# A two-layer transformer in one kernel: eight weight buffers filled four tiles ahead in the expert stages, and the second expert matrix read in place through a register's address

### What is the reference?

```python
def _L0_ffn_ref(x, g1, be1, mix_w, mix_b, g2, be2, router_w, w1, b1, w2, b2):   # D=128, F=512, E=8
    ...
    topw, topi = jax.lax.top_k(probs, TOP_K)
    combine = jnp.sum(jax.nn.one_hot(topi, E, dtype=flat.dtype) * topw[..., None], axis=1)
    h = jax.nn.silu(jnp.einsum('td,edf->tef', flat, w1) + b1)
    y = jnp.einsum('tef,efd->ted', h, w2) + b2
    out = jnp.einsum('te,ted->td', combine, y)
    return res + out.reshape(B, S, D)

def _L1_ffn_ref(h, gate_w, w1, b1, w2, b2):                                     # D=128, F=256, E=14
    ...
    hh = jnp.einsum('nd,edf->nef', x, w1) + b1
    hh = jax.nn.gelu(hh, approximate=False)
    all_out = jnp.einsum('nef,efd->ned', hh, w2) + b2
    ...
    moe_out = w[:, 0:1] * out0 + w[:, 1:2] * out1

x = x + _layernorm(_L0_attn_ref(_layernorm(x), ...))
x = x + _layernorm(_L0_ffn_ref(_layernorm(x), ...))
x = x + _layernorm(_L1_attn_ref(_layernorm(x), ...))
x = x + _layernorm(_L1_ffn_ref(_layernorm(x), ...))
```

### What was edited?

The second matrix moves to the end of each expert's row of `weights` and is left out of the copies. TensorE reads the tile's expert from the table into a register, once in each step, and takes the second matrix from `weights` at an address made with that register. There are eight tile buffers in place of four, and VectorE and ScalarE copy four tiles ahead in place of two, waiting for the tile four before, as they did, by the new distance; GpSimd still copies three tiles ahead and waits for an older tile. A copy is then 645 elements for each partition instead of 1157 (VectorE, layer 0), 133 instead of 645 (ScalarE, layer 0) and 387 instead of 643 (both, layer 1).

```diff
-        self.b1, self.b2, self.number = F + R.chunks * C, F + R.chunks * (C + 1), F + R.chunks * (C + 1) + C
-        self.weights = sb("weights", [P, n, self.number + 1])
-        self.w1, self.tail = self.weights[:, :, 0:F], self.weights[:, :, F:self.number]
-        self.tile = sb("tile", [P, 4, self.number + 1])
+        self.b1, self.b2, self.number = F, F + R.chunks, F + R.chunks + C
+        self.w2 = self.number + 1
+        self.weights = sb("weights", [P, n, self.w2 + R.chunks * C])
+        self.w1 = self.weights[:, :, 0:F]
+        self.tile = sb("tile", [P, 8, self.number + 1])
...
 def experts_tensor(pe, nc, R, X, W):
+    pe.wait_ge(*R.weights_there)
...
         if is_slot(R, s - 1):
             i = (k - 1) % 2
-            pe.wait_ge(*copied(X, k - 1, i4))
+            e = expert_of(pe, R, s - 1)
             pe.wait_ge(X.hidden_ready, c)
...
             for f in range(R.chunks):
                 last = mm(W.m_ps[:, i, 0:C], X.hidden[:, (k - 1) % 4, f * P:(f + 1) * P],
-                          X.tile[:, (k - 1) % 4, F + f * C:F + (f + 1) * C],
+                          X.weights[:, bass.ds(e, 1), X.w2 + f * C:X.w2 + (f + 1) * C].rearrange("p a f -> p (a f)"),
                           start=(f == 0), stop=(f == R.chunks - 1))
...
 def experts_scalar(act, nc, R, X, W):
-        if is_slot(R, s + 2) and k % 2 == 1:
-            e = expert_of(act, R, s + 2)
-            if begun(c - 1):
-                act.wait_ge(X.out_ready, c - 1)
+        if is_slot(R, s + 4) and k % 2 == 1:
+            e = expert_of(act, R, s + 4)
+            if begun(c - 3):
+                act.wait_ge(X.out_ready, c - 3)
                 act.sem_inc(W.passed, 1)
             first = R.width if R.layer == 0 else 0
-            nc.scalar.activation(X.tile[:, (k + 2) % 4, first:], X.weights[:, bass.ds(e, 1), first:]
+            nc.scalar.activation(X.tile[:, (k + 4) % 8, first:], X.weights[:, bass.ds(e, 1), first:X.w2]
                                  .rearrange("p a f -> p (a f)"), ACT.Copy).then_inc(X.copied[1], 1)
...
 def experts_vector(dve, nc, R, X, W):
-            if k % 2 == 0:
-                e = expert_of(dve, R, s + 2)
-                if begun(c - 1):
-                    dve.wait_ge(X.out_ready, c - 1)
-                v.tensor_copy(X.tile[:, (k + 2) % 4, :], X.weights[:, bass.ds(e, 1), :]
-                              .rearrange("p a f -> p (a f)")).then_inc(X.copied[0], 1)
+        if is_slot(R, s + 4) and k % 2 == 0:
+            e = expert_of(dve, R, s + 4)
+            if begun(c - 3):
+                dve.wait_ge(X.out_ready, c - 3)
+            v.tensor_copy(X.tile[:, (k + 4) % 8, :], X.weights[:, bass.ds(e, 1), 0:X.w2]
+                          .rearrange("p a f -> p (a f)")).then_inc(X.copied[0], 1)
...
 def experts_gpsimd(pool, nc, R, X, W):
-            if begun(c):
-                pool.wait_ge(X.up_full, c)
+            if begun(c - 4):
+                pool.wait_ge(X.up_full, c - 4)
                 pool.sem_inc(W.passed, 1)
-            nc.gpsimd.tensor_copy(X.tile[:, (k + 3) % 4, 0:R.width], X.weights[:, bass.ds(e, 1), 0:R.width]
+            nc.gpsimd.tensor_copy(X.tile[:, (k + 3) % 8, 0:R.width], X.weights[:, bass.ds(e, 1), 0:R.width]
                                   .rearrange("p a f -> p (a f)")).then_inc(X.w1_copied, 1)
```

More of the change, by code:

```diff
@@ L1339, in experts_tensor @@
     turned = [W.o_ps, W.misc]
-    F = R.width
+    pe.wait_ge(*R.weights_there)
     def body(s, k, i4):
@@ L1356, in body @@
             for f in range(R.chunks):
-                last = mm(W.s_ps[:, i, f * P:(f + 1) * P], X.tile[:, (k + 1) % 4, f * P:(f + 1) * P],
+                last = mm(W.s_ps[:, i, f * P:(f + 1) * P], X.tile[:, (k + 1) % 8, f * P:(f + 1) * P],
                           X.rows_t[:, i, :], start=True, stop=True)
@@ L1390, in body @@
                 last = nc.scalar.activation(X.hidden[:, (k + 1) % 4, f * P:(f + 1) * P], W.s_ps[:, i, f * P:(f + 1) * P], func,
-                                            bias=X.tile[:, (k + 1) % 4, X.b1 + f:X.b1 + f + 1])
+                                            bias=X.tile[:, (k + 1) % 8, X.b1 + f:X.b1 + f + 1])
             last.then_inc(X.hidden_ready, 1)
-        if is_slot(R, s + 2) and k % 2 == 1:
-            e = expert_of(act, R, s + 2)
-            if begun(c - 1):
-                act.wait_ge(X.out_ready, c - 1)
+        if is_slot(R, s + 4) and k % 2 == 1:
+            e = expert_of(act, R, s + 4)
+            if begun(c - 3):
+                act.wait_ge(X.out_ready, c - 3)
                 act.sem_inc(W.passed, 1)
             first = R.width if R.layer == 0 else 0
-            nc.scalar.activation(X.tile[:, (k + 2) % 4, first:], X.weights[:, bass.ds(e, 1), first:]
+            nc.scalar.activation(X.tile[:, (k + 4) % 8, first:], X.weights[:, bass.ds(e, 1), first:X.w2]
                                  .rearrange("p a f -> p (a f)"), ACT.Copy).then_inc(X.copied[1], 1)
-    tile_sweep(act, R, body, 2)
+    tile_sweep(act, R, body, 4)
 def experts_vector(dve, nc, R, X, W):
@@ L1429, in body @@
                 dve.sem_inc(W.passed, 1)
-            v.scalar_tensor_tensor(X.ids[:, b:b + 1], X.rows[:, (k - 1) % 8, C + 1:C + 2], X.tile[:, b, X.number:],
+            v.scalar_tensor_tensor(X.ids[:, b:b + 1], X.rows[:, (k - 1) % 8, C + 1:C + 2], X.tile[:, (k - 1) % 8, X.number:],
                                    X.rows[:, (k - 1) % 8, C:C + 1], ALU.not_equal, ALU.add)
-            v.tensor_tensor(X.out[:, b, :], W.m_ps[:, (k - 1) % 2, 0:C], X.tile[:, b, X.b2:X.number],
+            v.tensor_tensor(X.out[:, b, :], W.m_ps[:, (k - 1) % 2, 0:C], X.tile[:, (k - 1) % 8, X.b2:X.number],
                             ALU.add).then_inc(X.out_ready, 1)
-    tile_sweep(dve, R, body, 2)
+    tile_sweep(dve, R, body, 4)
     body(R.slots, R.slots, 0)
@@ L1569, in load_weights @@
     w1, b1, w2_dram, b2 = W.experts[R.layer]
-    w2, bias1, bias2 = X.tail[:, :, 0:R.chunks * C], X.tail[:, :, R.chunks * C:R.chunks * (C + 1)], X.tail[:, :, R.chunks * (C + 1):]
+    w2, bias1, bias2 = X.weights[:, :, X.w2:], X.weights[:, :, X.b1:X.b2], X.weights[:, :, X.b2:X.number]
     sp.dma_start(X.w1[:, :, :], w1.rearrange("e p f -> p e f")).then_inc(X.weights_loaded, 16)
@@ L1650, in fold_experts_vector @@
     dve.wait_ge(W.experts_full, 1)
-    bias = X.tail[:, :, R.chunks * C:R.chunks * (C + 1)]
+    bias = X.weights[:, :, X.b1:X.b2]
     nc.vector.tensor_tensor(bias, bias, W.s_ps[:, 0, 0:R.n * R.chunks].rearrange("p (e f) -> p e f", f=R.chunks),
```

### What did one profiled run look like?

One profiled execution on the slowest core, in us unless ns is written; L12 is line 12 of the kernel. 1 busy time (PEld: TensorE's weight loads), 2 busy tenths in 40 slices (PEclk: granted clock), 3 DMA queues, 4 the chain that ended last, 5 costly groups with the idle time before them and its releaser, 6 DMA issues. The chain is left out here.

```text
span 2769.1 us, 62924 instructions
## 1 busy us (share of the span) xinstructions
PE 2078.1 (75%) x17788; PEld 1333.5 (48%) x17788; DVE 1774.0 (64%) x5291; ACT 1424.1 (51%) x3258; POOL 1056.1 (38%) x1213
## 2 busy tenths in 40 slices
PE   2799998998999839999449988888888882466600
PEld 1355554555555438888315554544444541455500
DVE  4777776777777424444477888777778763344466
ACT  0366565666666616666215656555555662355500
POOL 2113343434343465666421233333333225455511
PEclk9999999999999959999769999999999995799955
DMA  6232233223422032222342433343333303222244
GB/s 144 73 93 60 80 102 87 68 79 87 103 68 73 27 103 58 59 60 58 67 119 79 114 102 83 96 107 96 91 88 106 97 21 104 63 74 73 70 125 121
DMA packets 212521, 233.89 MB, mean 84 GB/s; under 512 B 30572, under 2 KB 191916, under 8 KB 204012
## 3 DMA queue, kind: packets, MB, share of 16 engines
q1 hardware_dynamic: 192236, 193.55, 26.8%
q0 software_dynamic: 17792, 36.76, 4.5%
q10 hardware_dynamic: 2240, 0.44, 0.1%
HBM read 127.98 MB, written 103.72 MB: 84 GB/s over the span
## 5 line engine op out<-in xcount | busy, mean ns | idle before, releaser
L493 DVE TENSOR_REDUCE neg_max<-m_ps 128x1 f32<-128x384 f32 (+3 forms) x1408 | 862.3, 638 | 339.6 <-PE m_ps L218 326.8
L377 ACT ACTIVATE probs<-s_ps 128x1024 f32<-128x1024 f32 (+3 forms) x1024 | 693.2, 702 | 436.3 <-PE s_ps L180 428.0
L218 PE MATMUL m_ps<-k_stack,q_stack 128*128 128x128 bf16 (+3 forms) x2048 | 515.9, 307 | 0.0
L180 PE MATMUL s_ps<-q_stack,k_stack 128*128 128x512 bf16 (+3 forms) x2048 | 508.1, 303 | 0.0
L213 PE MATMUL m_ps<-causal_sb,ident_sb 128*128 128x128 bf16 (+2 forms) x1408 | 354.9, 252 | 167.6 <-DVE neg_max L493 106.8
L178 PE MATMUL s_ps<-ident_sb,causal_sb 128*128 128x128 bf16 x2048 | 412.0, 222 | 31.2 <-ACT probs L377 19.4
L1456 POOL DMA_INDIRECT token_out<-x_out,x_ids x278 | 294.8, 1060 | 243.5 <-DVE x_out L1432 198.4
L196 PE MATMUL o_ps<-probs,v_aug 128*32 128x512 f32 (+3 forms) x4096 | 382.3, 445 | 0.0
L1390 ACT ACTIVATE x_hidden<-s_ps,x_tile 128x128 f32<-128x128 f32 x828 | 243.7, 366 | 198.8 <-PE s_ps L1357 188.9
L1357 PE MATMUL s_ps<-x_rows_t,x_tile 128*128 128x128 f32 x1656 | 246.5, 286 | 121.6 <-ACT x_tile L1399 94.3
L1196 POOL DMA_INDIRECT sorted_in<-route_rows,route_row x256 | 255.8, 999 | 196.7 <-DVE route_row L1041 113.8
(11 more groups left out here) (207 smaller groups left out, 2804.1 us busy)
## 6 DMA issues: line engine op xcount, KB each, us to landing
q_stack<-stack_dram SPq DMA_DIRECT2D x64, 512.0 KB
k_stack<-stack_dram SPq DMA_DIRECT2D x64, 512.0 KB
stack_dram<-part SPq DMA_DIRECT2D x64, 384.0 KB
x_rows<-sorted_in SPq DMA_DIRECT2D x278, 65.0 KB, 1.8
stack_dram<-part SPq DMA_DIRECT2D x64, 256.0 KB
stack_dram<-part SPq DMA_DIRECT2D x64, 128.0 KB
route_shared<-token_out SPq DMA_DIRECT2D x16, 512.0 KB, 4.1
last_got_sb<-token_out SPq DMA_DIRECT2D x16, 512.0 KB, 4.2
```

Source lines behind the costliest of these rows:

```text
L180: last = mm(bank[:, 0:T - kt * P], A.k_stack[:, cur, half, pair, kt * P:(kt + 1) * P], A.q_stack[:, cur, pair, kt * P:T], start=False, sto ...
L218: last = mm(bank[:, h - h0, :], A.q_stack[:, nxt, pair, qt * P:(qt + 1) * P], A.k_stack[:, nxt, half, pair, 0:keys], start=False, stop=(h ...
L377: do(A.probs[:, g % 4, :, 0:T - kt * P], W.s_ps[:, 2 * (g % 2):2 * (g % 2) + 2, 0:T - kt * P], ACT.Exp, scale=SCALE).then_inc(A.probs_read ...
L493: v.tensor_reduce(A.neg_max[:, ph, qt, h0:h0 + heads], W.m_ps[:, g % 2, 0:heads * (qt + 1) * P].rearrange("p (h k) -> p h k", h=heads), AX ...
```

### How long did it take before?

| | before |
|---|---|
| time, median of 3 runs | 2768.82 us (2768.59 to 2769.83) |
| time of the profiled execution | 2770.92 us, span 2769.1 us |
| TensorE busy (matmul) | 2078.1 us, 75% |
| VectorE busy | 1774.0 us, 64% |
| ScalarE busy | 1424.1 us, 51% |
| GpSimd busy | 1056.1 us, 38% |
| mean granted TensorE clock | 0.92 |
| first matrix multiply of the expert stages | 1038.9 us to 2630 us, in two stretches |

### Did it help?

Run time went down by 2.4%.

The changed kernel takes 2701.47 us, median of 4 runs (2699.14 to 2702.11), against 2768.7 us for the kernel before; the ratio is 0.9756, 95% interval 0.9739 to 0.9772. It is 67 us faster, where the prediction had 2703 us for the changed kernel.

What follows compares the result with a forecast made beforehand. The prediction took layer 1 to be held by TensorE's wait on ScalarE's weight copies and layer 0 by TensorE, 91% busy. Gains of about 55 and 12 us, 67 us together, gave 2703 us, range 2670 to 2752 us.

Steps and rivals of the forecast that it cites:

- The wait on the copies goes: Layer 1: TensorE's wait on ScalarE's weight copy, 0.66 us a tile, 94 us over 142 tiles, should go.
- What layer 0 can give: Layer 0: TensorE is 91% busy, so 29 us idle over 136 tiles is all there is; gain about 12 us.
- The load is hidden behind queued matmuls: TensorE's register load before each second matmul: mostly hidden, 0.25 us exposed in layer 1 and 0.1 in layer 0.
- Layer 1 to 1.4 us a tile: Layer 1: some 1.4 us a tile in place of 1.79 us, a gain of about 55 us.
- The next floor of layer 1: Layer 1: GpSimd's scatter with its issue, 1.16 us a tile, is the next floor and close.
- The other side, slower if the sequencer did not run ahead: Both layers: load shows in full, say 0.7 us a tile; time near 2835 us; chance 0.09 for slower.
- The sum: Both expert stages: gains of about 12 us in layer 0 and 55 us in layer 1, 67 us together.

### Why the time was predicted well and its two parts were not

The main cause of the gain is that TensorE no longer waits for the copies of the weights: with eight buffers and copies four tiles ahead alone, and the second matrix still copied, the kernel took 2681.2 us, 86 us less than before (ratio 0.9689, 0.9673 to 0.9705). The other half of the change, reading the second matrix in place, takes some 19 us of that back: the whole change has 2701.5 us (ratio 0.9756, 0.9739 to 0.9772), and the in-place read alone with four buffers made the kernel 20 us slower, 2787.8 us (1.0076). The cause of this loss is the load of the expert's number into a register of TensorE: with the first expert's second matrix at a fixed address for every tile the time was 2674.1 us, and with one load for each layer and the address still made from the register 2678.8 us, ratios of 0.9665 and 0.9666.

Point by point:

- **The wait on the copies goes.** Right. The prediction had 74.3 us of TensorE's idle time in 200 us of layer 1 behind ScalarE's copy, and after it was 0.0.
- **What layer 0 can give.** Too low. The prediction took the visible idle time, 29 us, as all there was, and 12 us of it as the gain. The stage gave 34.7 us. One step that failed was to take TensorE's busy time for a floor: 767 records in 90.7 busy us before are 0.118 us each, and 880 records in 100.0 us after are 0.114 us each. That is 2.01 and 1.93 us a tile, 11 us over 136 tiles. A matmul record lasts 0.275 us but in a row the next one starts some 0.11 us after it (eight in a row last 1.06 us), so each stop of the chain adds busy time, and when the gaps close, it goes. The other step was the load, taken as 0.1 us a tile where it cost 0.04 us, another 8 us.
- **The load is hidden behind queued matmuls.** Half right: the sequencer does run ahead in layer 0 and hardly in layer 1. The prediction had the register load on TensorE exposed for 0.1 us a tile in layer 0 and 0.25 us in layer 1. Against a fixed address the load cost 5.5 us on 136 tiles, 0.04 us each, in layer 0. In layer 1 there were 59.5 us of issue for 123 tiles, 0.48 us each, ahead of the weight loads of the second matmul. The load with its register instructions holds the sequencer for about 0.6 us, and a second one in each tile cost 0.59 us a tile in layer 0, with the clock at 1.00: the first load had used up nearly all the lead that there was.
- **Why the one layer hides it.** In layer 0 TensorE has 17 records a tile, 1.93 us of work; in layer 1 it has 9, about 1.0 us at the same 0.114 us. The difference of 1.62 us a tile in layer 1 and a load of 0.6 us leaves about 1.0 us that the sequencer needs for its waits, addresses and matmuls, as much as the array's work, so it gains no lead that a load could use up. This split is worked out from these numbers and was not tested by itself, but single rounds of the trace agree. In layer 1 the sequencer of the changed kernel took up a load at 2441.0 us, when the engine had already begun, at 2440.90 us, the last weight loads queued ahead of it, which last 0.52 us. In layer 0 it took up a load at 1201.2 us, before the engine began, at 1201.38 us, the 0.97 us of weight loads ahead of it. The Trainium skill, "Advanced Engine Details and Errata", section Sequencer Loop, has the sequencer push engine instructions into a queue, and when it executes a control instruction, "Other engine instructions can be read & queued while ucode executes". The trace of layer 0 agrees as far as the queue goes, with TensorE busy 100.0 of 100 us across the loads; whether further instructions are queued during a load, no run here shows.
- **Layer 1 to 1.4 us a tile.** Missed: 1.62 us, a gain of 26.7 us where the prediction had about 55. The sum that failed is 1.13 us of TensorE's work and 0.25 us of exposed load. The trace of the changed kernel has 0.30 us idle ahead of the second matmul and 1.32 us busy (about 81 us for 61.7 tiles in 100 us). The work did not grow, nine records at 0.114 us being 1.03 us, but the chain, which before stopped once in two tiles, now stops at every tile, and the second matmul's records last 299 ns on average in place of 275. So 0.59 us of the 1.62 us is not work, nearly the whole load.
- **The next floor of layer 1.** The prediction named GpSimd's scatter at 1.16 us, which was not reached. Another came first: without the load, and with the second matrix still copied, the layer ran at 1.49 us a tile, as TensorE then waited for the rows of the tile from DRAM (12.5 us and 3.9 us of waits in 100 us ahead of the transposes' weight loads). SyncE issued the transfers of these rows every 1.49 us and itself waited for nothing, so its own instructions, a register load among them, set that pace; this is read from the trace and was not tested. The prediction did not have this floor. So removing the load from the changed kernel is worth 21.4 us on 142 tiles, 0.15 us each, as things stand.
- **The other side, slower if the sequencer did not run ahead.** This rival had the load in full, 0.7 us, at every tile, and about 2835 us. It did not come: layer 0 hid the load. In layer 1, where the load was hardly hidden, its 0.6 us still cost less than the wait on the copies had. With two loads in each tile the kernel took 2880.9 us (ratio 1.0406).
- **The sum.** The predicted 67 us (12 and 55) and the measured 67 us (34.7, 26.7 and some 7 us between the stages) agree by luck: layer 0 gave 23 us more than predicted, layer 1 gave 28 us less, and 7 us came from outside the stages. They lie where no instruction was changed: that part lasted 1030.4 us before, 1023.1 us after, and 1021 to 1028 us in the traces of the other kernels. The kernel before ranged over 2762 to 2774 us in other runs, and the cause of these 7 us stays open.

Shorter copies, the other thing that the in-place read brings, are worth little once the copies lie off the path: the fixed address with short copies had stages of 265.2 and 211.6 us, and the kernel with eight buffers, no register load and long copies 267.9 and 212.0 us.

### What carries over to other kernels?

More buffers and a longer lead pay when the chain shows an engine waiting for a copy that itself waits for an old buffer; once that wait is gone, shortening the same copy is worth next to nothing. A register load in the stream of the engine that sets the pace must be paid for by queued work: set its 0.6 us against the lead that the sequencer can gain in each round, not against the matmuls that stand before it in the source. When looking for the next floor, count the instructions of the engine that only issues transfers too: here SyncE's came to 1.49 us a tile. When a change has two halves, time each alone: here one gave 86 us and the other took 19 back, and the sum looked like a plain success.

### What did the runs show of the hardware?

- A value read from a table in SBUF into a register of TensorE's sequencer is a load of 0.30 us within a sequence of about 0.6 us, and a second one in each tile cost 0.59 us a tile. The Trainium skill, "Runtime: NRT & Kernel Launch", section Instruction fetch mechanics, gives about 200 ns per register for TENSOR_LOAD, where the page means register loads from HBM. The one here reads SBUF and took 300 ns, and the measurement decides.
- SyncE, with a register load of 0.27 us and a DMA issue of 0.33 us among its instructions for each tile, issued one transfer every 1.49 us without a wait, 67 in 100 us.
- Fresh addresses from a register, four matmuls a tile in layer 0 and two in layer 1, cost nothing visible: a ratio of 0.9666 against 0.9665 with fixed addresses.
- With two loads a tile TensorE was busy 68 of 100 us in a stretch of layer 1, and its granted clock was 0.87 there, so part of the time it ran at 1.2 GHz in place of 2.4 GHz. With one load it was busy 82 of 100 us, and the clock was 1.00. The kernel before, busy 63 of 100 us in layer 1, had 1.00 as well, so the busy time alone does not tell them apart.
- The profile names the event that came last before a start. Ahead of the second matmul it named VectorE's add for 32.0 us in 200 us; with the register load removed it had 0.2 us in 150 us, and the adds had stayed.
